# Rotary attention: the lower halves of queries and keys subtracted on GpSimd, its probability halves in pieces of 512 columns, heads unrolled

**Profiler page.** How to read it: one execution, slowest core, us unless ns; L and a number is a source line. 1 busy time by engine, 2 the same in 40 slices (tenths; PEclk the granted TensorE clock), 3 DMA queues, 4 the chain that set the end, 5 groups by cost and what they waited for, 6 DMA issues and landing times. The chain is left out here.

```text
span 2162.5 us, 41004 instructions
## 1 busy us (share of the span) xinstructions
PE 1908.8 (88%) x12784; PEld 1680.5 (78%) x12784; DVE 1705.1 (79%) x3488; ACT 1365.7 (63%) x2756; POOL 1095.3 (51%) x715
## 2 busy tenths in 40 slices
PE   5998999999999999999989999975699999987971
PEld 4887878878788787887877878874599999984751
DVE  3898898998989989898898898976656666666825
ACT  2777777777777677777777777763455656553120
POOL 2666666767666666666666766740223222220061
PEclk8999999999999999999999999996799999998996
DMA  5676666665767666676666675750111120005065
GB/s 123 128 134 125 136 137 125 136 134 117 148 120 138 129 122 135 121 137 136 124 133 127 128 142 115 139 111 8 52 39 33 32 53 18 21 13 180 1 170 145
DMA packets 633315, 230.63 MB, mean 107 GB/s; under 512 B 585275, under 2 KB 605499, under 8 KB 633235
## 3 DMA queue, kind: packets, MB, share of 16 engines
q1 hardware_dynamic: 630163, 225.46, 50.5%
q0 software_dynamic: 3072, 4.20, 1.0%
HBM read 34.80 MB, written 10.49 MB: 21 GB/s over the span
## 5 line engine op out<-in xcount | busy, mean ns | idle before, releaser
L516 POOL TENSOR_TENSOR l_halves<-l_probs,l_halves 128x1024 f16<-128x1024 f32 (+7 forms) x384 | 649.2, 1702 | 390.7 <-ACT l_halves L696 390.7
L797 DVE CAST l_pT_lo<-l_turned 128x1024 fp32r<-128x1024 f16 (+1 forms) x320 | 400.8, 1256 | 15.1 <-PE PV L618 13.6
L616 PE MATMUL PV<-l_pT_hi,l_v_hi 128*128 128x256 f32 (+1 forms) x1152 | 334.2, 290 | 51.3 <-DVE l_pT_lo L797 22.1
L687 ACT ACTIVATE l_probs<-S,l_neg_max 128x1024 f32<-128x1024 f32 (+3 forms) x224 | 224.7, 1003 | 173.8 <-DVE l_neg_max L786 171.4
L617 PE MATMUL PV<-l_pT_lo,l_v_hi 128*128 128x256 f32 (+1 forms) x1152 | 325.8, 283 | 0.0
L618 PE MATMUL PV<-l_pT_hi,l_v_lo 128*128 128x256 f32 (+1 forms) x1152 | 325.1, 282 | 0.0
L696 ACT ACTIVATE l_halves<-l_probs 128x1024 f16<-128x1024 f32 (+7 forms) x384 | 306.6, 803 | 24.9 <-DMA l_turned<-l_halves 22.0
L708 ACT ACTIVATE l_pT_hi<-l_turned 128x1024 fp32r<-128x1024 f16 (+1 forms) x320 | 306.4, 968 | 24.0 <-PE PV L618 20.2
L616 PEld LDWEIGHTS PV<-l_pT_hi,l_v_hi 128*128 128x128 f32 x1152 | 221.1, 192 | 71.9 <-issue 46.4
L775 DVE TENSOR_REDUCE l_part_max<-S 128x1 f32<-128x1024 f32 (+3 forms) x224 | 242.5, 1082 | 20.6 <-PE S L600 14.7
L511 POOL TENSOR_TENSOR l_direct<-l_direct,l_swapped 128x512 f32<-128x512 f32 x128 | 200.6, 1567 | 104.3 <-DMA l_swapped<-l_crossed 104.3
(11 more groups left out here) (270 smaller groups left out, 5517.4 us busy)
## 6 DMA issues: line engine op xcount, KB each, us to landing
l_swapped<-l_crossed SPq DMA_DIRECT2D x256, 128.0 KB, 2.4
l_w_raw<-in_wqkv SPq DMA_DIRECT2D x16, 384.0 KB, 4.4
l_turned<-l_halves SPq DMA_TRANSPOSE x384, 4.2
moe_wgu<-in_w_gu SPq DMA_DIRECT2D x16, 352.0 KB
routed<-moe_zeros SPq DMA_DIRECT2D x4, 1024.0 KB, 8.5
moe_y_routed<-routed SPq DMA_DIRECT2D x8, 512.0 KB, 7.4
l_late_hi<-l_v_hi SPq DMA_DIRECT2D x28, 128.0 KB, 2.3
l_late_lo<-l_v_lo SPq DMA_DIRECT2D x28, 128.0 KB, 2.4
```

Source lines behind the costliest of these rows:

```text
L516: pool.tensor_tensor(halves[:, n % 3, 0:m, 1, :], probs[:, n % 3, 0:m * P].rearrange("p (n c) -> p n c", c=P), halves[:, n % 3, 0:m, 0, :] ...
L616: pe.matmul(PV[:, cols], v_hi[:, k, :], hi, start=(k == 0), stop=False)
L687: act.activation(probs[:, n % 3, 0:piece_blocks(i, p) * P], scores_of(i, p), ACT.Exp, bias=neg_max[:, i:i + 1], scale=SCALE0, accum_out=pa ...
L797: dve.tensor_copy(pT_lo[:, CHUNKS.index((j, g)) % 2, 0:m, :], turned[:, SHARES.index((j, g // 2)) % 3, start:start + m, 1, :, :].rearrange ...
```

**Timings so far.**

- time, median of 3: 2162.62 us (2161.67 to 2165.07)
- profiled execution, its own time: 2164.3 us
- its span: 2162.5 us
- busy over the span: PE 1908.8 (88%), DVE 1705.1 (79%), ACT 1365.7 (63%), POOL 1095.3 (51%)
- mean granted PE clock: 0.963 of full speed
- `halve_low` (L516) between 500 and 1400 us: 245 operations
- GpSimd's 128x512 rotary add (L511): 1567 ns mean
- 1024-column cast (L797): one that begins with GpSimd idle, at 763.40 us: 0.68 us

**Computes.**

```
q, k, v = (einsum('bsd,dnh->bsnh', x, w) for w in (wq, wk, wv))
q, k = llama_rope(q), llama_rope(k)          # pairs rotated by position
logits = einsum('bqnh,bknh->bnqk', q / sqrt(128), k), causal mask
probs = softmax(logits)                      # float32
x = layernorm(x + einsum('bqnh,nhd->bqd', einsum('bnqk,bknh->bqnh', probs, v), wo))
x = layernorm(x + ball_projection(x))
x = layernorm(x + sliding_window_attention(x))
x = layernorm(x + mixture_of_experts(x))
```

**Patch.** GpSimd takes over `lower` for queries and keys (eight subtractions of 128x512 a head). Its `halve_low` is issued in pieces of at most four blocks (512 columns) in place of one operation of up to 1024. VectorE keeps the cast `widen_low`. The sum of two parts of a row's total is a `tensor_scalar` for each tile in place of one `tensor_tensor` for two. The heads are unrolled on all engines, so that every wait has a constant. All five lists of steps, and the PSUM banks in the list of TensorE, are ordered anew.

```diff
 VECTOR_ORDER = """        (the end of the list)
-    values_low0+ maximum8.0+ widen_low1.0+ maximum8.1+ negate8+ accumulate7 maximum9.0+ mix_low0+ widen_low2.0+
-    values_low1+ lower3.0+ widen_low2.1+ maximum9.1+ mix_low1+ negate9+ accumulate0+ maximum10.0+ maximum10.1+
-    widen_low3.0+ negate10+"""
+    maximum6.0+ mix_low7 negate6+ maximum7.0+ multiply3.0+ maximum8.0+ maximum8.1+ negate7+ accumulate7 mix_low0+
+    widen_low2.0+ negate8+"""
 POOL_ORDER = """
-    halve_low9.1 halve_low10.0 halve_low10.1 halve_low11.0 split+ halve_low11.1 halve_low12.0 halve_low12.1
-    halve_low13.0 halve_low13.1 halve_low14.1 rotate0.1+ halve_low14.0 halve_low15.0 rotate0.0+ halve_low15.1
-    rotate1.1+ halve_low0.0+ halve_low1.0+ rotate1.0+ halve_low2.0+ halve_low3.0+ rotate2.1+ halve_low4.0+ rotate2.0+
-    halve_low5.0+ rotate3.1+ rotate3.0+ halve_low6.0+ halve_low7.0+ split_out+ halve_low8.0+ halve_low8.1+
-    halve_low9.0+"""
+    halve_low7.0 halve_low8.0 halve_low8.1 lower3.0 halve_low9.0 halve_low9.1 halve_low10.0 halve_low10.1 split+
+    halve_low11.0 halve_low11.1 halve_low12.0 rotate0.1+ halve_low12.1 halve_low13.0 halve_low13.1 rotate0.0+
+    lower0.1+ halve_low14.1 halve_low14.0 halve_low15.0 rotate1.1+ lower0.0+ lower1.1+ halve_low15.1 rotate1.0+
+    rotate2.1+ halve_low0.0+ lower1.0+ halve_low1.0+ lower2.1+ halve_low2.0+ halve_low3.0+ rotate2.0+ lower2.0+
+    rotate3.1+ halve_low4.0+ halve_low5.0+ lower3.1+ split_out+ halve_low6.0+ rotate3.0+"""
...
+            def lower(head, c, x):          # the same on VectorE is removed
+                cols = slice(c * BANK, (c + 1) * BANK)
+                pool.wait_ge(upper_done, due(head, 0, "upper", c, x))
+                pool.tensor_tensor(qk_lo[:, x, cols], direct[:, PARTS.index((c, x)) % 2, :], qk_hi[:, x, cols].bitcast(F32),
+                                  ALU.subtract).then_inc(lower_done, 1)
...
             def halve_low(head, i, p):
-                pool.tensor_tensor(halves[:, n % 3, 0:m, 1, :], probs[:, n % 3, 0:m * P].rearrange("p (n c) -> p n c", c=P),
-                                   halves[:, n % 3, 0:m, 0, :], ALU.subtract).then_inc(halved_low, 1)
+                for b in range(0, m, 4):
+                    e = min(m, b + 4)
+                    last = pool.tensor_tensor(halves[:, n % 3, b:e, 1, :], probs[:, n % 3, b * P:e * P].rearrange("p (n c) -> p n c", c=P),
+                                              halves[:, n % 3, b:e, 0, :], ALU.subtract)
+                last.then_inc(halved_low, 1)
...
-            turn(-1, (1,))                  # so on all four engines
-            turn(0, (0, 1))
-            with pool.Fori(1, H0 - 1) as h:
-                turn(h, (0, 1))
-            turn(H0 - 1, (0,))
+            for h in range(-1, H0):
+                turn(h, aheads_of(h))
...
-                    dve.tensor_tensor(row_sum[:, two], part_sum[:, two, 0], part_sum[:, two, 1], ALU.add).then_inc(sum_done, 1)
-                    dve.wait_ge(sum_done, at(head[0], 4, 4 * head[1] + j - 3))
+                    for i in (2 * j, 2 * j + 1):
+                        dve.tensor_scalar(row_sum[:, i:i + 1], part_sum[:, i, 0:1], part_sum[:, i, 1:2], 1.0,
+                                          ALU.add, ALU.mult).then_inc(sum_done, 1)
+                    dve.wait_ge(sum_done, at(head[0], 8, 8 * head[1] + 2 * j - 6))
```

More of the change, by code:

```diff
@@ L243 @@
 TENSOR_ORDER = """
[L244 to L248, removed]
@@ L249 @@
-    scores8.1:6+ scores9.0:0+ values1:4+ scores9.1:6+ mix1.0+ out0:5+ scores10.0:2+ scores10.1:4+ mix2.0+ mix2.1+
-    out1:6+"""
-SCALAR_ORDER = """
[L252 to L262, removed]
@@ L263 @@
-VECTOR_ORDER = """
[L264 to L271, removed]
-    values_low0+ maximum8.0+ widen_low1.0+ maximum8.1+ negate8+ accumulate7 maximum9.0+ mix_low0+ widen_low2.0+
-    values_low1+ lower3.0+ widen_low2.1+ maximum9.1+ mix_low1+ negate9+ accumulate0+ maximum10.0+ maximum10.1+
-    widen_low3.0+ negate10+"""
@@ L275 @@
-POOL_ORDER = """
-    halve_low9.1 halve_low10.0 halve_low10.1 halve_low11.0 split+ halve_low11.1 halve_low12.0 halve_low12.1
-    halve_low13.0 halve_low13.1 halve_low14.1 rotate0.1+ halve_low14.0 halve_low15.0 rotate0.0+ halve_low15.1
-    rotate1.1+ halve_low0.0+ halve_low1.0+ rotate1.0+ halve_low2.0+ halve_low3.0+ rotate2.1+ halve_low4.0+ rotate2.0+
-    halve_low5.0+ rotate3.1+ rotate3.0+ halve_low6.0+ halve_low7.0+ split_out+ halve_low8.0+ halve_low8.1+
-    halve_low9.0+"""
+    out0:1 mix1.0 scores9.1:4 values2:5 out1:6 mix2.0 mix2.1 scores10.0:0 scores10.1:4 scores11.0:2 out2:5 mix3.0
@@ new lines @@
+    scores11.1:6 values3:5 mix3.1 scores12.0:0 scores12.1:2 scores13.0:5 project0.1:4+ mix4.0 out3:1 scores13.1:2
+    mix4.1 mix4.2 scores14.0:0 scores14.1:5 project0.0:4+ scores15.0:2 mix5.0 out4:4 scores15.1:0 project1.1:5+
+    mix5.1 mix5.2 project1.0:4+ project2.1:6+ out5:3 project2.0:5+ mix6.0 project3.1:2+ mix6.1 mix6.2 mix6.3
+    scores0.0:4+ scores1.0:3+ scores2.0:6+ scores3.0:1+ out6:0 mix7.0 project3.0:4+ values0:3+ mix7.1 scores4.0:0+
+    mix7.2 scores5.0:5+ mix7.3 scores6.0:0+ scores7.0:2+ scores8.0:5+ mix0.0+ out7:1 scores8.1:0+ values1:4+
@@ new lines @@
+    scores9.0:2+"""
+SCALAR_ORDER = """
+    values_high1 exponent8.0 exponent8.1 halve_high8.0 mix_high1 exponent9.0 upper3.0 widen_high2.1 halve_high8.1
+    exponent9.1 halve_high9.0 values_high2 mix_high2 widen_high3.0 widen_high3.1 halve_high9.1 exponent10.0
+    exponent10.1 halve_high10.0 halve_high10.1 values_high3 exponent11.0 exponent11.1 mix_high3 halve_high11.0
+    widen_high4.0 widen_high4.1 halve_high11.1 exponent12.0 exponent12.1 halve_high12.0 widen_high4.2 exponent13.0
+    halve_high12.1 halve_high13.0 exponent13.1 mix_high4 widen_high5.0 exponent14.0 halve_high13.1 exponent14.1
+    widen_high5.1 widen_high5.2 upper0.1+ halve_high14.1 exponent15.0 halve_high14.0 mix_high5 halve_high15.0
+    widen_high6.0 upper0.0+ exponent15.1 widen_high6.1 widen_high6.2 upper1.1+ halve_high15.1 widen_high6.3
+    widen_high7.0 mix_high6 widen_high7.1 exponent0.0+ halve_high0.0+ upper1.0+ exponent1.0+ exponent2.0+
+    halve_high1.0+ exponent3.0+ upper2.1+ halve_high2.0+ halve_high3.0+ widen_high7.2 values_high0+ widen_high7.3
+    widen_high0.0+ upper2.0+ exponent4.0+ halve_high4.0+ exponent5.0+ mix_high7 halve_high5.0+ upper3.1+ exponent6.0+
+    widen_high1.0+ halve_high6.0+ mix_high0+ exponent7.0+ widen_high2.0+ halve_high7.0+"""
@@ new lines @@
+VECTOR_ORDER = """
+    maximum9.0 values_low1 accumulate0 maximum9.1 negate9 widen_low2.1 mix_low1 accumulate1 widen_low3.0 values_low2
+    mix_low2 maximum10.0 maximum10.1 negate10 accumulate2 maximum11.0 maximum11.1 widen_low3.1 negate11 widen_low4.0
+    widen_low4.1 values_low3 maximum12.0 mix_low3 maximum12.1 negate12 maximum13.0 multiply0.1+ widen_low4.2
+    accumulate3 maximum13.1 negate13 widen_low5.0 widen_low5.1 maximum14.0 maximum14.1 mix_low4 negate14 multiply0.0+
+    maximum15.0 widen_low5.2 maximum15.1 accumulate4 negate15 multiply1.1+ mix_low5 widen_low6.0 widen_low6.1
+    accumulate5 widen_low6.2 multiply1.0+ widen_low6.3 multiply2.1+ widen_low7.0 mix_low6 maximum0.0+ maximum1.0+
+    negate0+ maximum2.0+ maximum3.0+ negate1+ negate2+ negate3+ widen_low7.1 widen_low7.2 accumulate6 multiply2.0+
+    multiply3.1+ widen_low7.3 maximum4.0+ negate4+ widen_low0.0+ values_low0+ maximum5.0+ negate5+ widen_low1.0+
+    maximum6.0+ mix_low7 negate6+ maximum7.0+ multiply3.0+ maximum8.0+ maximum8.1+ negate7+ accumulate7 mix_low0+
+    widen_low2.0+ negate8+"""
@@ L281 @@
 QUEUE_ORDER = """
-    turn9.0 turn9.1 turn10.0 turn10.1 turn11.0 load+ turn11.1 turn12.0 turn13.0 swap0.1+ turn12.1 turn13.1 swap0.0+
-    turn14.0 turn14.1 turn15.0 swap1.1+ swap1.0+ turn15.1 turn0.0+ swap2.1+ turn1.0+ turn2.0+ swap2.0+ turn3.0+
-    swap3.1+ turn4.0+ turn5.0+ swap3.0+ turn6.0+ turn7.0+ load_out+ turn8.0+ turn8.1+"""
+    turn7.0 turn8.0 turn8.1 turn9.0 turn9.1 turn10.0 load+ turn10.1 turn11.0 swap0.1+ turn11.1 turn12.0 swap0.0+
+    turn13.0 turn12.1 turn13.1 swap1.1+ turn14.0 turn15.0 swap1.0+ turn14.1 swap2.1+ turn15.1 turn0.0+ turn1.0+
@@ L287, in steps_of @@
+    swap2.0+ turn2.0+ turn3.0+ swap3.1+ turn4.0+ turn5.0+ swap3.0+ load_out+ turn6.0+"""
 def steps_of(order):
@@ L334, in rotary_attention, with aheads_of @@
                     PER[name] += 1
+    def aheads_of(h):
+        return (1,) if h < 0 else (0, 1) if h < H0 - 1 else (0,)
     def due(head, back, name, *which):
@@ L531, in turn @@
                         rotate(head, *which)
+                    elif name == "lower":
+                        lower(head, *which)
                     else:
@@ L549, in open_bank @@
                 h = head[0]
-                body = LOOP if not isinstance(h, int) else LAST if h == H0 - 1 else h
+                body = LAST if h == H0 - 1 else min(h, LOOP)
                 for other, of, back in held_by[body, name, which]:
@@ L760, in multiply @@
                 last.then_inc(multiplied, 1)
```

(2 more changed lines are left out.)

**Effect.** New time over old: 1.0078, so slower.

The changed kernel takes 2180.54 us (median of 6, 2172.30 to 2192.41), the kernel before 2164.20 us (2161.67 to 2166.64) in the same comparison: a ratio of 1.0078, 95% interval 1.0048 to 1.0108. It is slower by 16 us where 56 us less were forecast.

A forecast was written before the change was run, and what follows sets the result against it. TensorE sets the pace in the loop of heads, so its idle 6.6 us a head caps the gain; 2.2 us from waits on VectorE plus 1.4 from issue, times 15, is 54 us: 2108 us, 8 times in 10 between 2065 and 2150.

The forecast's parts named there:

- Unrolled heads with constant waits would save 1.4 us a head of issue time: TensorE in the loop of heads: constant waits and the missing loop edge shorten issue waits by some 1.4 us a head.
- VectorE would fall by 9.5 us a head, with 2 us from shorter casts: VectorE per head: from 79.5 to about 70 us, by eight lowerings gone (7.6 us) and casts 2 us shorter.
- Its reading that casts wait for GpSimd: VectorE's casts, mean 1.325 us but 0.68 with GpSimd idle, seem to wait for GpSimd operations of up to 2.25 us.
- About half of TensorE's idle 6.6 us a head would go: TensorE in each head: 2.2 us less waiting on VectorE and some 1.4 us less on issue, of 6.6 us idle.
- TensorE's matmul time would stay: TensorE in the heads: no stated step; the gain was counted only from its idle 6.6 us a head.
- The way to the slower side was a GpSimd too full: GpSimd, in order at about 74 us a head, delays scores and transposes: heads 1.5 us longer, 2185 us; slower 0.10.

**Why the prediction was wrong.**

The main cause of the slower kernel is the unrolling of the heads, above all TensorE's. With the loop over heads put back on four engines and all else as changed, the kernel took 2136.1 us in place of 2180.5; with the loop back on TensorE alone 2138.4. So unrolling costs 44 us, and the rest of the change gains 27 against the kernel before (2136.1 against 2163.1), which leaves the loss of 16 to 17 us.

- **Unrolled heads with constant waits would save 1.4 us a head of issue time: wrong in sign, and the step that failed.** I priced the loop's edge and the register counts that go, not that instructions have to be fetched all along: unrolling costs 44 us, about 3 us a head. Between 110 and 1430 us the instruction queues moved 121 packets, against 25 before and 27 with the loop back. The 65 packets of 16 KB take 1.1 us each on a DMA engine. Packets under 512 B that took over 500 ns rose from 72 to 893, and 635 of these overlap one of the 65 in time, though the 65 are under way in only 5.4% of the stretch. The slowest transpose landed after 6.4 us in place of 5.0 before and 5.1 with the loop back. In 900 us VectorE's cast, whose result TensorE needs, waited 40.5 us for transposes, up to 4.4 us at once; with the loop back on all engines 22.7, with it on TensorE alone 23.0. ScalarE's waits for transposes, 87.7 us against 13.9 before, are mostly not from unrolling: with the loop back they are still 62.8. Laid beside a looped head, the first step to start over 0.5 us late is, in 8 of 14 heads, one of ScalarE or GpSimd that waits for a DMA. The Trainium skill, "Runtime: NRT & Kernel Launch", section "Instruction fetch mechanics", says that an engine's instructions are refilled in blocks of 16 KiB over DMA; the packets of TensorE's list are of that size, those of the other engines' lists in this trace of 8 KB. The same section calls the cost "mostly hidden" and says that kernels prefer full unrolling where possible; these measurements say otherwise for a kernel whose DMA engines are 70% busy, and they decide. The Trainium skill, "DMA: Bandwidth & Descriptors", section "Queues, rings and completion order", has each DMA engine go round its queues a packet at a time; small packets that stand behind a 1.1 us one agree with it.
- **Unrolling costs less with the old lists of steps.** With the heads of the kernel before unrolled and nothing else changed it took 2174.6 us against 2163.0, 12 us more. With the lists of the change it costs 44. A likely reason, not shown by a run of its own, is that there the transposes are waited for often even in a loop: 62.8 us of ScalarE's time in 900, against 13.9 before.
- **VectorE would fall by 9.5 us a head, with 2 us from shorter casts: about right, in part by luck.** It fell from 79.5 us a head to 67.0 (268.6 us in 360), and the 1024-column cast from 1325 to 1146 ns, 2.9 us a head. But the forecast put the shorter cast down to GpSimd's pieces, and with only the heads of the kernel before unrolled, without pieces, the cast already took 1174 ns. Its reading that casts wait for GpSimd fits: with GpSimd idle they took 0.68 us.
- **About half of TensorE's idle 6.6 us a head would go: about right for its part, hidden by the rest.** I took 2.2 us in each of 15 heads, 33 us, from VectorE's relief; the change without unrolling gains 27, and TensorE is then idle 42.9 us of 1000 where it was 73.1, 2.8 us a head less. That VectorE's relief did this, and not the new order, wasn't told apart. In the changed kernel itself the idle time stayed: 360 - 333.56 is 26.4 us of 360, for 27.0 before.
- **TensorE's matmul time would stay: not spoken of, and wrong.** The sum took it as fixed. Its clock fell to the lower of its two levels (1.2 GHz in place of 2.4) 16 times between 110 and 1430 us, 85 us in all, and never in the kernel before. In the 4 us ahead of each fall began a stretch of 1.0 to 2.4 us in which TensorE stood idle. With 16 idle matmuls put into the 2.4 us wait of each head, the falls were 5 and the kernel took 2168.4 us, 12 us less. The falls stay with the loop back (15 of them, 72 us), so they lower the gain of 27; by how much isn't sure, for a kernel with 9 falls (the exchange told below) took only 2 us less.
- **The way to the slower side was a GpSimd too full: not what happened.** GpSimd is busy 69.0 us a head where 74 were forecast, for its subtraction takes 1.31 us and not 1.57 (8 of them make the whole rise of 10.4 us), and with the same full list and the loop back the kernel took 2136.1 us. It does cause the one 2.4 us wait a head, for VectorE's product waits for its subtraction and a cast stands behind it. With that cast moved ahead of the product the clock fell 9 times in place of 16 and the kernel took 2178.2 us, hardly less: other waits took the place.

What stays open: that the large packets do their harm by delaying transposes, and not by something else that goes with TensorE's unrolling, rests on the counts and times above and on the loop back on TensorE alone; the trace doesn't tell which DMA engine a packet ran on, and no run changed the packets by themselves. That run also gave TensorE its waits from registers again. What the place of the subtraction, the pieces and the new lists are worth each was not told apart: with the subtraction back on VectorE, at places of my choice, the kernel took 2252.3 us: TensorE then waited 26.6 us in 900 for that subtraction, and its clock fell 32 times.

**What to carry to other kernels.**

Unrolling trades a loop's edge for a steady stream of instruction packets through the same DMA engines that carry the data. Before unrolling a long list, count its bytes and ask who waits for small DMAs: put the loop back on the engine with the longest list first, here 42 of 44 us for one engine. A bundle of edits can hide a gain of 27 us behind a loss of 44; price each part, above all the one that looks like bookkeeping.

**What the runs showed of the hardware.**

- A loop body of one head (on TensorE about 1090 records, matmuls and weight loads together) ran 14 times with hardly any instruction packet: 25 between 110 and 1430 us for all engines together.
- One instruction packet of 16 KB takes 1.1 us on its DMA engine (mean of 65), where the median packet of the data queue takes 18 ns. The instruction queues take 0.4% of the DMA engines' time; the loop over heads, which all but empties them, made the kernel 2% faster. The 16 KB packets are under way in 5.4% of that time, and 71% of the small packets that took over 500 ns overlap one.
- A VectorE cast of 128x1024 from float16 took 0.68 us whenever GpSimd was idle throughout (12 times in the kernel before, 26 in the changed one) and up to 2.66 us otherwise.
- TensorE's clock fell to half after single waits of 1.0 to 2.4 us in a stretch where it is 93% busy by the profile. Waits of up to 1.5 us, once or more in each head, brought no fall in the kernel before, and 5 of the 15 waits of 2.4 us in the changed kernel brought none either, so the length of one wait alone doesn't decide it. More work in the wait made the kernel faster.
